# Value products of four heads cut into three pieces, with the side work of attention moved to other heads

## The edit

`values` takes a piece: key block 0, key block 1, key blocks 2 and 3. The pieces of a group of four heads stand behind the score pairs of the next three heads instead of all behind the first. The copy of the result moves two heads later. The side work gets other places, so that most of it that is bulky stands behind every fourth head, where no piece is; four heads (3, 7, 11, 15) now hold two uses of `work`. Two rounds of VectorE statistics move as well, and the two prologue steps use an offset of 3 in place of 4. No instruction is added or removed.

```diff
+PIECES = [(0,), (1,), (2, 3)]
...
-        SLOTS = [(1, "turn_ctx", 3, "old"), (2, "turn_out", 0, "old"), (3, "project", 0, "old"), (4, "turn_x", 0, "new2"),
-                 (5, "turn_max", 1, "cur"), (6, "q", 0, "new2"), (7, "k", 0, "new2"), (8, "turn_ctx", 0, "cur"),
-                 (9, "turn_ctx", 1, "cur"), (10, "v", 0, "new"), (11, "turn_max", 0, "new"), (12, "gate_turn", 0, "old"), (13, "turn_ctx", 2, "cur"),
-                 (14, "gate", 0, "old")]
+        SLOTS = [(3, "turn_ctx", 3, "old"), (3, "turn_x", 0, "new2"), (4, "turn_max", 1, "cur"), (5, "turn_out", 0, "old"),
+                 (6, "q", 0, "new2"), (7, "k", 0, "new2"), (7, "turn_ctx", 0, "cur"), (9, "project", 0, "old"),
+                 (11, "turn_ctx", 1, "cur"), (11, "v", 0, "new"), (12, "turn_max", 0, "new"), (14, "gate_turn", 0, "old"),
+                 (15, "gate", 0, "old"), (15, "turn_ctx", 2, "cur")]
...
-        EARLY = 4
+        EARLY = 3
...
-            def values(b, par, g):
-
-                pe.wait_ge(s["exp_done"], b * (3 * H) + 12 * (g + 1))
-
-                if not (isinstance(b, int) and b == 0 and g == 0):
-                    pe.wait_ge(s["out_read"], b * NGRP + g)
-                for j in (0, 1, 2, 3):
+            def values(b, par, g, piece):
+
+                if piece == 0:
+                    pe.wait_ge(s["exp_done"], b * (3 * H) + 12 * (g + 1))
+                    if b * NGRP + g > 0:
+                        pe.wait_ge(s["out_read"], b * NGRP + g)
+                for j in PIECES[piece]:
                     pcol, q0 = PCOL[j]
                     for t in range(4):
...
-                ins.then_inc(s["pv_done"], 1)
+                if piece == len(PIECES) - 1:
+                    ins.then_inc(s["pv_done"], 1)
...
-                    if h == 0 and 0 <= like - 1 < NB:
-                        values(b - 1, 1 - par, 3)
-                    if h in (4, 8, 12) and 0 <= like < NB:
-                        values(b, par, h // 4 - 1)
+                    if h < len(PIECES) and 0 <= like - 1 < NB:
+                        values(b - 1, 1 - par, 3, h)
+                    if h >= 4 and h % 4 < len(PIECES) and 0 <= like < NB:
+                        values(b, par, h // 4 - 1, h % 4)
...
-                    if h == 0 and 0 <= like - 1 < NB:
+                    if h == 2 and 0 <= like - 1 < NB:
                         outputs(b - 1, 3)
-                    if h in (4, 8, 12) and 0 <= like < NB:
+                    if h in (6, 10, 14) and 0 <= like < NB:
                         outputs(b, h // 4 - 1)
...
-                    if h == 1 and 0 <= like and like + 2 < NB:
+                    if h == 0 and 0 <= like and like + 2 < NB:
                         norm_stats(b + 2)
-                    if h == 5 and like >= 1:
+                    if h == 9 and like >= 1:
                         row_stats(b - 1, number_of(like, base, "project", 0))
```

## What the kernel has to compute

```python
q = heads(ln(x) @ Wq.T + bq); k = heads(ln(x) @ Wk.T + bk); v = heads(ln(x) @ Wv.T + bv)   # 16 heads of 8
sim  = einsum('bhid,bhjd->bhij', q, k) + bias[h, i, j]        # second layer: a scale, no bias
sim  = sim + causal                                           # -inf above the diagonal
attn = softmax(sim, axis=-1)
out  = einsum('bhij,bhjd->bhid', attn, v).reshape(b, n, d) @ Wo.T + bo
x    = x + out                                                # then: x = x + ffn(ln(x)), routed top 2 of 8
```

## Where the time went without the edit

| | us |
|---|---|
| median of 3 runs | 1524.15 (1516.87 to 1525.06) |
| profiled execution / its span in the trace | 1517.33 / 1515.6 |
| TensorE matmuls (PE) busy | 1162.1 (77%) |
| VectorE (DVE) busy | 1021.2 (67%) |
| ScalarE (ACT) busy | 828.9 (55%) |
| GpSimd (POOL) busy | 680.7 (45%) |
| score products and values of the first attention layer | about 95 to 455 |
| the same of the second | about 814 to 1187 |

### One profiled run, no edit

One profiled execution on the slowest core, in us unless ns is written; L12 is line 12 of the kernel. 1 busy time (PEld: TensorE's weight loads), 2 busy tenths in 40 slices (PEclk: granted clock), 3 DMA queues, 4 the chain that ended last, 5 costly groups with the idle time before them and its releaser, 6 DMA issues. The chain is left out here.

```text
span 1515.6 us, 28093 instructions
## 1 busy us (share of the span) xinstructions
PE 1162.1 (77%) x9830; PEld 714.2 (47%) x9830; DVE 1021.2 (67%) x3395; ACT 828.9 (55%) x1644; POOL 680.7 (45%) x789
## 2 busy tenths in 40 slices
PE   1388998999884879998237788988998427999970
PEld 0134444444443658876113344444444226887850
DVE  4497888888614847755379778888872175776772
ACT  2126777766552857765123567766756125776740
POOL 3113466454114357760365744344411237773276
PEclk9999999999986989999655799999998658999985
DMA  4835455555003027896264433334410046988222
GB/s 121 137 64 138 131 130 151 141 126 151 33 15 130 24 46 222 242 201 173 59 140 74 112 84 81 74 87 103 94 26 9 21 143 142 250 251 212 64 79 73
DMA packets 120776, 172.44 MB, mean 114 GB/s; under 512 B 23350, under 2 KB 90486, under 8 KB 117366
## 3 DMA queue, kind: packets, MB, share of 16 engines
q1 hardware_dynamic: 109500, 149.40, 36.8%
q0 software_dynamic: 9984, 20.47, 7.7%
q10 hardware_dynamic: 1152, 0.79, 0.3%
HBM read 111.82 MB, written 58.77 MB: 113 GB/s over the span
## 5 line engine op out<-in xcount | busy, mean ns | idle before, releaser
L929 DVE CUSTOM_DVE_ANT_0 a_row_ps<-a_row_ps,a_rowbias 128x512 f32<-128x512 f32 (+3 forms) x512 | 233.5, 522 | 50.9 <-PE a_row_ps L693 32.3
L929 DVE CUSTOM_DVE_ANT_0 m_row_ps<-m_row_ps,m_rowmask 128x512 f32<-128x512 f32 (+3 forms) x512 | 233.4, 522 | 35.3 <-PE m_row_ps L693 35.0
L805 ACT ACTIVATE m_prob<-m_col_ps 128x512 f32<-128x512 f32 (+1 forms) x384 | 174.5, 529 | 92.1 <-PE m_col_ps L313 92.1
L805 ACT ACTIVATE a_prob<-a_col_ps 128x512 f32<-128x512 f32 (+1 forms) x384 | 174.5, 529 | 88.4 <-PE a_col_ps L268 88.3
L693 PE MATMUL a_row_ps<-a_ks,a_qs 64*128 64x512 bf16 (+3 forms) x512 | 126.7, 332 | 53.9 <-DVE a_rowmax L929 29.1
L693 PE MATMUL m_row_ps<-m_ks,m_qs 64*128 64x512 bf16 (+3 forms) x512 | 129.7, 338 | 44.7 <-DVE m_rowmax L929 25.9
L687 PE MATMUL m_col_ps<-m_qs,m_ks 64*128 64x512 bf16 (+3 forms) x512 | 119.0, 317 | 27.9 <-ACT m_prob L805 18.2
L1584 DVE TENSOR_TENSOR f_hl<-f_hid,f_hh 128x512 fp32r<-128x512 f32 x124 | 92.2, 768 | 64.3 <-ACT f_hh L1432 62.6
L687 PE MATMUL a_col_ps<-a_qs,a_ks 64*128 64x512 bf16 (+3 forms) x512 | 116.1, 314 | 22.7 <-ACT a_prob L805 15.4
L1234 POOL DMA_INDIRECT f_xg<-x_rows,f_index x92 | 100.8, 1095 | 57.1 <-PE f_turn_ps L1319 26.7
L1234 POOL DMA_INDIRECT g_xg<-x_rows,g_index x92 | 99.6, 1083 | 42.5 <-issue 23.8
(11 more groups left out here) (376 smaller groups left out, 2944.6 us busy)
## 6 DMA issues: line engine op xcount, KB each, us to landing
f_w<-w_halves SPq DMA_DIRECT2D x46, 512.0 KB, 5.6
g_w<-w_halves SPq DMA_DIRECT2D x46, 512.0 KB, 5.0
qk_parts<-a_qkp SPq DMA_DIRECT2D x96, 128.0 KB, 2.3
qk_parts<-m_qkp SPq DMA_DIRECT2D x96, 128.0 KB
w_halves<-a_pair SPq DMA_DIRECT2D x18, 512.0 KB, 3.2
a_qs<-qk_parts SPq DMA_DIRECT2D x16, 384.0 KB
a_ks<-qk_parts SPq DMA_DIRECT2D x16, 384.0 KB
m_qs<-qk_parts SPq DMA_DIRECT2D x16, 384.0 KB
```

The lines of the kernel that those rows point to most:

```text
L805: nc.scalar.activation(prob[h % NPB][:, SEQ * i:SEQ * i + width], col_ps[i][:, 0:width], ACT.Exp).then_inc(s["exp_done"], 1)
L929: ins = nc.vector.tensor_tensor_reduce(row_ps[i][:, col:col + width], row_ps[i][:, col:col + width], bias, 1.0, MASK, ALU.add, ALU.max, ro ...
```

## A guess before measuring

VectorE was taken to set the pace in steady batches, its idle time mostly ended by TensorE. Savings of 46 us in steady batches and 10 us in last batches gave 1524 - 56 = 1468 us, range 1440 to 1502.

## On the chip

Change in run time: +0.41%.

The changed kernel took 1526.1 us against 1519.9 us before (medians of 20 runs each), a ratio of 1.0041 (95% interval 1.0025 to 1.0057): slower by about 6 us, where 1468 us were forecast. The profiled execution has a span of 1518.7 us.

What follows compares the result with a forecast made beforehand.

Steps and rivals of the forecast that it cites:

- 4.1 us of VectorE's gaps: Steady batch: VectorE idle time ended by TensorE that should remain after the change, of about 7.4 us counted before.
- VectorE sets the pace and its gaps at the value blocks go: Steady batch: VectorE is busy 39.1 of 47 us; its four gaps of roughly 0.8 to 2.1 us should vanish.
- 5.5 us: Steady batch: VectorE idle time per batch at the four value blocks, expected to go once pieces hide under heads.
- About 0.8 us at head 11: New VectorE gap of about 0.8 us, as TensorE waits for the work bank's first use to be read.
- 0.4 us at head 15: New VectorE gap of 0.4 us behind a head where two uses of the work bank stand.
- 1.8 us at head 7: VectorE gap at a context transpose, left standing at 1.8 us because a loaded ScalarE reads k.
- 1.1 us at the projection: VectorE gap of 1.1 us at the output projection, expected to stay as it was.
- 10 us from the last batches: Last batch of each layer, without row maxima: overlapping values with exponentials saves about 5 us each, 10 us together.
- The strongest way to the other side: Four two-use heads cost 2 us or more each, lower-clock pieces don't fit; about 1545 us, chance of slower 0.09.
- The 3.3 us saved per step: Steady batches: VectorE gap time saved in each of seven batches in two layers, 46 us in all.

## Afterwards

### Why the prediction was wrong

The changed kernel is 6 us slower (ratio 1.0041, 1.0025 to 1.0057) because dividing the value products saved some 75 us and the rest of the change, above all the new places of the side work, cost about as much. Three collisions made in moving that work took back 68 us: with the v projection, the ranking and the split of the maxima moved one place each, and the pieces kept, the kernel took 1458.5 us. The forecast left 4.1 us of VectorE's gaps in a steady step (one pass over the sixteen heads in the middle of a layer) where 7.4 had been; measured were 10.9 us in the first layer and 8.0 in the second.

- **VectorE sets the pace and its gaps at the value blocks go: right in the main.** With the products undivided again and all else as changed, the kernel took 1601.2 us, 75 us more than changed, and a steady step 4.5 and 4.6 us more. The forecast named 5.5 us for it, of which its rows bear out 4.5 (below).
- **About 0.8 us at head 11, where the second context and v share the `work` bank: the term of the sum that failed most.** It measured 2.17 us at head 11 and 1.3 us at head 12. The forecast named only TensorE's wait for the first use to be read. But v starts only when VectorE has read the context, and VectorE waits for v in turn; and TensorE ran at the lower clock there, so that v's eight products took 2.07 us where they take 1.16 at full clock. Some 0.9 of the 2.17 us is thus the clock, by estimate. With v alone behind head 10 the kernel took 1488.1 us, 36 us less than changed.
- **That moving work of VectorE costs nothing: an unsaid assumption, and wrong.** The sum had no term for it. Projection read, split and row statistics met at head 9, TensorE stood 2.07 us for a row bank, and ScalarE 3.30 us for TensorE. Splitting the maxima behind head 8 alone gave 1499.5 us, 22 us less. The rows don't show how much of that is the clock and how much the order; both changed together.
- **That GpSimd is not on the path: also unsaid, and wrong in the first layer.** The transposes of x were moved from head 4 to head 3. GpSimd, which takes in new weights and ranks a batch before it normalises x, had x ready no later than before, to 0.1 us (12.0 us into one step, where it had been 12.6), but TensorE now asked for it at 8.0 us, and stood 15.9 us in five steps. With the ranking moved behind the normalisation the kernel took 1509.8 us, 15 us less, nearly all in the first layer. In the kernel with all three moves 12.5 us of this wait are back, so this place isn't mended for good.
- **0.4 us at head 15, 1.8 us at head 7, 1.1 us at the projection: about right.** They measured under 0.3, 1.7, and 0.7 to 0.8 us. Gaps that the sum lacked stand at heads 5 and 6, 1.0 and 1.2 us together, and at head 14, 0.6 to 0.7 us, each behind a piece and a use of `work`; with the products undivided they are under 0.3 us, so the pieces don't hide in full.
- **10 us from the last batches: mis-sized, to the good.** The last batch alone took 10.4 us less in the first layer and 11.6 in the second, 22 us together.
- **The strongest way to the other side**, 2 us or more at each head with two uses, held at head 11, not at 7 (1.7 us) or 15. At head 3 it came out so in the first layer (2.4 us), but there TensorE waited for GpSimd and not for the first use. Its 9 us of gaps per step lie between the 10.9 and 8.0 measured; I gave it too little chance, though its condition, a wait, a use and a pair one behind the other, could be read from the program.

The 5.5 us don't fit the rows of the trace before. The gaps of that step are 1.10, 1.79 and 2.11 us and these two:

```profile
1007.68 0.70 DVE L929 CUSTOM_DVE_ANT_0 m_row_ps<-m_row_ps,m_rowmask 128x512 f32<-128x512 f32 x1 [1.53 <-PE m_row_ps L693]
...
1020.18 0.70 DVE L929 CUSTOM_DVE_ANT_0 m_row_ps<-m_row_ps,m_rowmask 128x512 f32<-128x512 f32 x1 [0.81 <-PE m_row_ps L693]
```

That is 7.3 us in all, and the 1.79 us at the context transpose is itself the gap behind one of the four value blocks. The forecast counted it among the gaps that go and left it standing at head 7 as well. With it and the projection's 1.10 us left, 4.5 us go. The 3.3 us saved per step in the sum is 7.4 less 4.1 and isn't touched by this.

What stays open: the moves of the statistics, the copy of the result two heads later and the prologue's offset weren't undone one by one.

The forecast total was near what the pieces can give: 1458.5 us with the three moves, against 1468. That is in part luck, for the split was another: measured from the kernel before, 24 us lie in steps 0 to 5 of the two layers and 32 from step 6 to the end, where some 40 and 17 had been put (step 6 is the last of the seven batches of the sum).

The clock's part has a page: the Trainium skill, "TensorE: Matmul & The Clock Gate", section "What's actually happening", says that the clock follows how busy the array has recently been, at 1.2 or 2.4 GHz. The trace agrees, with 0.54 granted after a stretch without any matmul and 1.00 before and after.

TensorE's busy time would have misled here: it fell from 1162.1 to 1142.7 us while the time rose. The Trainium skill, "Trainium Kernel Development and Optimization", section "Performance Expectations", calls matmul busy time a bad metric for how close a kernel is to its roofline. The two traces here show that it didn't follow the time either.

### What to carry to other kernels

When work that shares one buffer is put twice behind the same step, price the whole hand-over (the reader's end, the second use, then the next product), not the second use alone. When work is moved to make room on one engine, list what each of the other engines now does in that place, and whether their in-order queues still deliver what is next needed by the time at which it is now asked for; an engine busy for 45% of the span held the path here. A gain that doesn't show may be there: undo the main part inside the changed kernel before calling it worthless.

### What was not expected of the hardware

A burst on VectorE that left VectorE itself without any gap was followed, in this place, by 7.4 us in which TensorE was granted 0.54 of the clock: TensorE had stood 2.07 us for a row bank. Taking one part of the burst away, one head earlier, gave 22 us over the kernel. The clock didn't need that one long stand, though. With the burst spread, TensorE stood 0.80, 0.38 and 1.18 us in the same place of a second-layer step, and the 6.8 us from within the last of these were granted 0.50.
